# The third round's tiles gathered as wide rows in all four parts

### Which function is being tuned?

```python
def tok(idx, W, b):                      # order 4, vocab 1024
    x = contexts(idx, vocab, order)      # (16, 512, 4)
    Wt = W.T.reshape(order, vocab + 1, vocab)
    logits = b
    for k in range(order):
        logits = logits + Wt[k][x[..., k]]
    return logits

h = tok(x, W, b)
h = h + attn(layernorm(h), Win, ...)     # starts with einsum('blv,dv->bld', x, Win) + bin
h = h + ffn(layernorm(h), W, bias, A, Bf, coeffs, scales)
```

### Which lines change?

One constant changes. `APART` is the first tile whose parts 0 and 1 are gathered as wide rows; below it these two parts are gathered as a token gather of 1024 columns and a projected gather of 128. It goes from tile 24 to tile 16. Tiles 16 to 23 then take `whole(t, q)` for all q; their projected gathers, and the waits of GpSimd and VectorE for them, are gone from the program.

```diff
-APART = 3 * STEPS
+APART = 2 * STEPS
```

### What did one profiled run look like?

The page is one execution under the profiler, slowest core; times in us unless marked ns, Lnnn a source line. Parts: engine busy times, 40 slices in busy tenths (PEclk is TensorE's granted clock), DMA queues, the critical chain, the costliest instruction groups (busy, mean ns, idle before and its releaser), DMA issues.

```text
span 1678.9 us, 21317 instructions
## 1 busy us (share of the span) xinstructions
PE 1517.4 (90%) x6963; PEld 785.9 (47%) x6963; DVE 1341.5 (80%) x3224; ACT 528.3 (31%) x714; POOL 941.0 (56%) x973
## 2 busy tenths in 40 slices
PE   3478867879999999999999999999999999999999
PEld 3344443434544455445544554455545544455444
DVE  7545477688888888998899888988898899888443
ACT  3212242242333333343333333333333333222200
POOL 5724465757886666676666666666756674222100
PEclk9789978979999999999999999999999999999999
DMA  9995999816786677757775778577847782000001
GB/s 227 225 293 178 283 255 293 243 27 124 139 146 113 119 156 144 133 100 154 140 146 104 143 141 159 100 145 142 157 91 148 140 165 54 26 26 26 32 38 51
DMA packets 84910, 231.82 MB, mean 138 GB/s; under 512 B 9016, under 2 KB 21568, under 8 KB 83904
## 3 DMA queue, kind: packets, MB, share of 16 engines
q0 software_dynamic: 41472, 147.87, 49.8%
q1 hardware_dynamic: 41600, 79.45, 13.1%
q10 hardware_dynamic: 1728, 3.15, 0.5%
HBM read 192.68 MB, written 54.55 MB: 147 GB/s over the span
## 4 chain that ended last, share of the span: by engine, by line
PE 55%; DVE 13%; POOL 11%; DMA 10%; issue 7%; ACT 3%; SPq 0%; POOLq 0%; DVEq 0%; ACTq 0%
PE FO L932 9%; PE FO L933 9%; PE FO L934 9%; PE TF L950 8%; POOL G L439 3%; DMA G<-comb_hi,idx_hi 3%; DMA G<-tok_wt,idx_sb 2%; PE FW L756 2%; PE TF L756 2%; PE TC L756 2%; DMA G<-tok_w 2%; ACT fg L713 2%; PE FO L807 2%; PE F1a L853 2%; POOL conv L555 2%
## 5 line engine op out<-in xcount | busy, mean ns | idle before, releaser
L932 PE MATMUL FO<-we,ezT 128*128 128x512 f16 x1024 | 389.3, 380 | 0.0
L933 PE MATMUL FO<-we,ezT 128*128 128x512 f16 x1024 | 389.2, 380 | 0.0
L934 PE MATMUL FO<-we,ezT 128*128 128x512 f16 x1024 | 389.0, 380 | 0.0
L950 PE MATMUL TF<-fg,w 128*128 128x512 f32 x512 | 241.6, 594 | 0.0
L439 POOL DMA_INDIRECT G<-comb_hi,idx_hi x96 | 155.6, 1621 | 59.1 <-DMA G<-comb_hi,idx_hi 32.3
L659 ACT ACTIVATE conv<-TC,par 128x512 f32<-128x512 f32 x64 | 49.8, 777 | 423.7 <-PE TC L756 423.7
L1369 DVE TENSOR_TENSOR_SCAN conv<-sm,conv 128x512 f32<-128x512 f32 x128 | 174.6, 1405 | 10.1 <-POOL conv L555 9.9
L439 POOL DMA_INDIRECT G<-comb_lo,idx_sb x80 | 138.4, 1730 | 78.0 <-DMA G<-comb_lo,idx_sb 38.0
L439 POOL DMA_INDIRECT G<-tok_wt,idx_sb x80 | 131.9, 1649 | 52.9 <-DMA G<-tok_wt,idx_sb 37.6
L713 ACT ACTIVATE fg<-F1a,b1p,sm 128x512 f32<-128x512 f32 x128 | 99.5, 778 | 184.2 <-PE F1a L855 183.8
L934 PEld LDWEIGHTS FO<-we,ezT 128*128 128x128 f16 x1024 | 100.4, 98 | 121.4 <-issue 1.1
(11 more groups left out here) (234 smaller groups left out, 2934.4 us busy)
## 6 DMA issues: line engine op xcount, KB each, us to landing
out<-AR SPq DMA_DIRECT2D x58, 256.0 KB, 4.6
out<-oh SPq DMA_DIRECT2D x58, 256.0 KB, 4.5
we<-tok_w SPq DMA_DIRECT2D x8, 1024.0 KB, 16.4
G<-tok_w SPq DMA_DIRECT2D x8, 1024.0 KB, 16.0
comb_hi<-tok_wt SPq DMA_DIRECT2D x8, 1024.0 KB, 28.1
comb_lo<-tok_wt SPq DMA_DIRECT2D x8, 1024.0 KB, 31.2
we<-ffn_wt SPq DMA_DIRECT2D x4, 1024.0 KB, 7.9
ptab<-AR SPq DMA_DIRECT2D x8, 256.0 KB, 9.6
```

What stands on the lines that cost most here:

```text
L932: mm(FO[:, o], zh, we[:, v, 0, o], start=v == 0, stop=False)
L933: mm(FO[:, o], zh, we[:, v, 1, o], start=False, stop=False)
L934: last = mm(FO[:, o], zl, we[:, v, 0, o], start=False, stop=v == VC - 1)
L950: return mm(TF[:, :], w2[:, Lf, c, :], fg[:, c, :], start=c == 0, stop=c == FC - 1)
```

### How fast was the old version?

| | |
|---|---|
| measured, three runs | 1684.54, 1684.49, 1680.21 us; median 1684.49 |
| profiled execution | 1680.73 us, span 1678.9 us |
| TensorE matmuls busy | 1517.4 us (90%) |
| VectorE busy | 1341.5 us (80%) |
| GpSimd busy | 941.0 us (56%) |
| ScalarE busy | 528.3 us (31%) |
| mean granted TensorE clock | 0.971 |
| chain that ended last | PE 55%, DVE 13%, POOL 11%, DMA 10% |
| GpSimd gathers | comb_hi x96, comb_lo x80, tok_wt x80, and those of ptab |

### What did the forecast say?

TensorE was taken to bound the changed round, GpSimd mattering only where its gathers make roots late. Comparing rounds, 180.24 - 172.38 gave 7.9 us, of which 7.5 was taken: 1684.5 - 7.5 = 1677 us, between 1671 and 1682.

### What happened to the run time?

About level: a run takes 0.46% less time than it did.

The changed kernel took 1676.78 us (median of 14 runs, 1673.52 to 1679.34) against 1684.24 us of the kernel before (14 runs, 1680.21 to 1686.68). The ratio is 0.9954, with a 95% interval of 0.9946 to 0.9962: 7.5 us less, between 6.4 and 9.1 by the interval. The profiled execution of the changed kernel took 1673.52 us with a span of 1671.7 us. A ratio in this document is that of the runs of two kernels taken in the same comparison, without three executions far from all others (2035.01 and 2037.84 us at a mean granted clock of 0.745, and 5572.34 us), and it need not equal the ratio of the two medians.

The account below looks back on a forecast made before the run.

Parts of the forecast that it names:

- Most of the removed time is off the path: Second round: GpSimd loses 29 us of issuing, mostly off the path because it waits for VectorE in the middle steps.
- The late roots in step 2 and around the last two steps: TensorE idled before transposes because roots came late: 2.40 us, then 0.95 and 2.05 us, each with half a microsecond more.
- a queue of gathers ahead of the root: GpSimd's in-order stream of gathers makes the normalisations' small roots late, so VectorE and then TensorE wait; 0.95 and 2.05 us around the last two.
- A round whose length becomes that of the next one: Changed round becomes like the next, which already gathers wide: 180.24 against 172.38 us, a difference of 7.9 us.
- The deduction: Of the 7.9 us between the two rounds 7.5 was taken, since a little may belong to the output phase's start.
- a clock that has to recover: TensorE's clock after the idle times ahead of transposes: named as a further cost, with no size of its own.
- The copy that might still run: Low half of combined table still copying at first wide gather: 10 us wait, about 1687 us; unlikely, slower overall 0.03.
- Nothing later is altered: After the changed round: same work, TensorE bound, so the gain of 7.5 us should reach the end.

Follow-up runs that it names:

- fillers of 10 columns: Changed kernel with each of 16 dropped projected gathers replaced by a useless GpSimd power operation on 10 columns, without DMA: 1685.35 us against 1684.72 of the kernel before, ratio 1.0009.

### Why was the prediction right, and which of its terms were mis-sized?

The prediction was 1677 us, 7.5 us faster, from the place of the gathers in GpSimd's in-order stream. Measured were 1676.78 us, against 1684.24. The main cause is what it named: the 16 gathers of projected rows take GpSimd's time, and in a few steps that is time just ahead of roots on which VectorE and then TensorE wait. The number that shows it: with a small GpSimd operation of similar length in the place of each removed gather, and no DMA behind it, the changed kernel was back at 1681.8 us with 7 columns and at 1685.4 us with 10, where the kernel before took 1683.1 and 1684.7 in the same comparisons. The traffic and the completions of those gathers are absent in both; a small part of the gain may still be theirs, since the interval of the kernel with 7 columns (a ratio of 0.9982 to 1.0006 to the kernel before) reaches down to 3 us of it.

The change acts in round 1, in the steps k = 0 to 7. "Step 2 to 3" is here the time from the root ahead of the convolution in step 2, which GpSimd computes, to the same root in step 3, and "step 7 to 0" ends in round 2.

**Most of the removed time is off the path.** Right. GpSimd was busy 22.4 us less (918.6 against 941.0) and the kernel gained 7.5. With the gathers of the three middle tiles alone made wide, six of sixteen removed, the time was 1684.4 us against 1684.7, and steps 3 to 6, with five of the six, took 62.30 us against 62.27. There TensorE's matmuls set the length of a step, and GpSimd now only waits longer for VectorE: 21.4 us in all ahead of the convolution's root, against 9.8 (from step 1 of round 1 to step 1 of round 2).

**The late roots in step 2 and around the last two steps.** The prediction named three places where TensorE idled because a root came late: 2.40 us in step 2 (it says the second step, and its row stands in step k = 2), 0.95 and 2.05 us around the last two. Right in place. Step 2 to 3 fell from 22.50 us in one profile of the kernel before, and 24.32 in another, to 20.64, step 6 to 7 from 22.84 and 22.86 to 20.76, and step 7 to 0 from 25.07 and 24.67 to 22.99. With the first two tiles alone wide the kernel gained 4.2 us (2.4 to 6.1), and step 2 to 3 took 20.63 us and step 6 to 7 still 22.91; with the last three alone it gained 2.9 us (0.8 to 4.7), and the two took 24.24 and 20.76 us.

**What the root behind step 7 waits for.** The prediction had a queue of gathers ahead of the root; a landing stands in it too. The roots behind step 7 come after the gathers of parts 2 and 3 of one tile, and the program issues the second only when the first has landed. Before:

```profile
508.61 1.54 POOL L439 DMA_INDIRECT G<-comb_hi,idx_hi  x1 [0.31 <-issue]
...
517.03 1.54 POOL L439 DMA_INDIRECT G<-comb_hi,idx_hi  x1 [2.04 <-issue]
```

and after:

```profile
499.91 1.59 POOL L439 DMA_INDIRECT G<-comb_hi,idx_hi  x1 [0.30 <-issue]
...
508.26 1.53 POOL L439 DMA_INDIRECT G<-comb_hi,idx_hi  x1 [1.22 <-DMA G<-comb_hi,idx_hi]
```

Between the two passed 8.42 us before and 8.35 after. The first of them started 13.48 us after the root of step 7 before and 11.47 after: one removed gather stood ahead of it, and its 2.0 us are nearly all of the 2.1 that the step gained. The other removed gather of this step stood between the two, with 2.04 us of idle time behind it, and cost nothing. Between the same two gathers passed 7.8 to 8.4 us in four profiles with the projected gathers in this step and 7.5 to 8.4 in four without them, so the traces show no share of the removed traffic in it. It makes the step uncertain: with nothing changed in it, it took 23.73 to 26.06 us. With the small operations of 7 columns the first of the two started 12.64 us after the root and the second 7.67 us later, which is why little of this step's gain was undone there.

**A round whose length becomes that of the next one.** The prediction took the stretch from the convolution's root of step 1 in round 1 to that of step 1 in round 2, and expected it to become as long as the same stretch one round later. This sum gave 7.9 us and 7.5 after a deduction of 0.4 us, "since a little may belong to the start of the output phase". The total held, two of its terms did not. Against the profile from which it was read, the stretch fell by 6.2 us (180.24 to 174.05) and not by 7.5; the second profile of the kernel before has 181.94 us, mostly by the clock in step 2. The deduction was mis-sized: step 1 to 2 took 18.74 us in the changed round and 17.14 in the next one of the same execution, and in the kernel before it took 18.71 and 17.29. TensorE ran 88 matmuls in the former and 78 in the latter, so this is work of that step. The changed round stayed 1.4 us longer than the next (174.05 against 172.63), and 1.4 us, not 0.4, was what no gather could give back. That the total still came out at 7.5 us is in part luck: what follows, which the sum did not count, made up for it.

**What the stretch left out.** It began only at step 1, and the change also acts ahead of it. In step 0 one projected gather stood ahead of the root of the last input tile, and VectorE waited for that root. GpSimd and VectorE before (start, length, instruction, idle before):

```profile
363.53 1.56 POOL L439 DMA_INDIRECT G<-ptab,idx_sb  x1 [0.30 <-issue]
364.51 0.81 POOL L493 TENSOR_TENSOR ve_i<-mv_i,eps_t 128x1 f32<-128x1 f32 x1
365.40 0.56 POOL L495 TENSOR_TENSOR rs_i<-ve_i,mhalf 128x1 f32<-128x1 f32 x1
...
366.18 1.15 DVE L1302 SCALAR_TENSOR_TENSOR hB<-G,rs_i,bin_row 128x128 f32<-128x128 f32 x4 [1.30 <-POOL rs_i L495]
```

and after:

```profile
359.89 1.65 POOL L439 DMA_INDIRECT G<-comb_lo,idx_sb  x1 [0.17 <-issue]
360.99 0.78 POOL L493 TENSOR_TENSOR ve_i<-mv_i,eps_t 128x1 f32<-128x1 f32 x1
361.85 0.56 POOL L495 TENSOR_TENSOR rs_i<-ve_i,mhalf 128x1 f32<-128x1 f32 x1
...
363.40 1.14 DVE L1302 SCALAR_TENSOR_TENSOR hB<-G,rs_i,bin_row 128x128 f32<-128x128 f32 x4 [0.20 <-issue]
```

The wait of 1.30 us became 0.20, and step 0 to 1 fell from 33.55 us, and 34.09 in the second profile, to 32.62. With it the first two profiles show 0.9 + 6.2 = 7.1 us; against the second profile of the kernel before it is 9.4 us (216.03 to 206.67).

**The clock.** The prediction mentioned "a clock that has to recover" and gave it no size of its own. After 2.40 us of idle time in step 2 TensorE ran at a granted clock of 0.50 for about 3 us in one profile of the kernel before and for about 6 us in another, and the step was 1.8 us longer in the latter (24.32 against 22.50 us). The profile that the prediction was read from had the short form. The two other kernels that keep the gathers of these first steps had the long one (24.29 and 24.24 us), and the two with small operations in their place, after 2.58 and 2.11 us of idle time, the short one (22.51 and 22.72). So three of six had the long form, and the usual gain of this step is probably larger than the 1.9 us of the two first profiles. The Trainium skill, page "TensorE: Matmul & The Clock Gate", section "What's actually happening", says that the same kernel can run a different number of matmuls at the slow clock, at its start, from one run to the next; the traces show the like in the middle of a kernel, with three slow matmuls in one profile of the kernel before and eleven in the other. How often each form comes was not measured.

**The copy that might still run.** The prediction named a wait for the low half of the combined table, copied last, as its strongest way to slower, at 1687 us. It did not come: the first wide gather from that half, at 359.89 us, had 0.17 us of idle time ahead of it, the same as the token gather in its place before.

**Nothing later is altered.** Nearly so: from step 1 of round 2 to the last root of the convolution passed 981.8 us before and 982.8 after, a difference of the size that other executions show too (982.2 in the second profile of the kernel before, 981.9 to 984.5 in the other kernels). Ahead of round 1, where both kernels run the same instructions, the changed kernel's profile is 1.9 us ahead (333.38 against 335.26), which is no effect of the change. Single spans are therefore good to about 2 us, and the steps of the changed round to about half a microsecond where the clock did not move, except step 7 to 0, which is good to 1 us or so.

### What carries over to other kernels?

The price of a gather on an in-order engine is paid by what stands behind it: count the gathers ahead of each small root, and ask in which steps the bottleneck engine idles just after it, instead of adding up the busy time saved. A later round that already has the changed form gives the size of the gain, if the stretch compared begins where the change begins, and if the steps hold the same number of matmuls. Where the program lets a gather go only when another has landed, a gather ahead of the first delays the root, and one between the two can be free. Merging a narrow gather into a wide one of the same rows costs next to nothing here (1763 ns against 1665), so the number of indirect DMAs is what to reduce.

### What did the runs show of the hardware that had not been expected?

- A gap of 2.40 us on TensorE cost more than itself: the granted clock fell to 0.50 behind it, for about 3 us in one execution and about 6 in another, while gaps of 0.51 and 0.65 us at the same kind of place left it at 1.00. Removing a short wait on another engine can thus bring back more than the wait. In between, the length of the gap did not decide it. Ahead of the first transpose of round 2 the clock fell after gaps of 2.05 us (0.59 from 525 to 528 us, kernel before) and 3.04 us (0.52 from 527 to 530 us, middle tiles wide), and stayed at 1.00 after 1.50 us (second profile of the kernel before) and 1.92 us (fillers of 10 columns). In step 7, with those fillers, it fell after only 1.73 us (TensorE's row, and the window behind it with the granted clock third from the end):

```profile
500.24 0.66 PE L756 MATMUL TC<-ident,conv 128*128 128x128 f32 x4 [1.73 <-DVE conv L1204]
503.00:506.00 3.00, 3.00 (x9) 1.08 (x8) 2.86 (x6) 1.17 (x1) 3.00 (x3) 0.59 0.48 103
```

- A GpSimd power operation of 128 partitions took 1.01 us for 4 columns and 0.56 for 1 where it computed roots, but the fillers took 2.21 us for 7 and 2.63 for 10, so a length worked out from the roots was too short. The fillers had other operands, and whether that or the surroundings made them longer was not tried.
- Indirect DMAs of 128 rows held GpSimd for 1800, 1665 and 1763 ns with rows of 512, 4096 and 4608 bytes. The Trainium skill, page "GPSIMD Engine Reference", section "When to use GPSIMD", says that cores of GpSimd generate the descriptors of such a DMA themselves. The traces do not show which cores do it; they agree in so far as the time that a gather held the engine did not follow its bytes.
